# Low levels of a chunked delta rule on TensorE: tiles of 64 rows and columns with block-diagonal factors, 8 products per group in place of 16

## The chip, the cores and the metric

The kernel runs on all 8 cores of one Trainium2 chip. Each core computes one of 8 batch elements and exchanges nothing with the others. The time is that of the slowest core, in microseconds. A core has a matrix engine (TensorE, PE in the profile), a vector engine (VectorE, DVE), a scalar engine (ScalarE, ACT), GpSimd (POOL) and a queue engine (SyncE, SP) that issues the DMA transfers. PE writes its results to PSUM, here 8 banks of 128 partitions by 512 floats, and DVE and ACT copy them from there to SBUF.

## The reference, cut to what matters

One layer of gated delta-rule attention with 32 heads of size 128 over 256 tokens, and two gated feed-forward layers behind it. The time goes mostly to the attention:

```python
q, k, v = (silu(short_conv(h @ w)) for w in (wq, wk, wv))       # 32 heads of 128
g = -exp(A_log) * softplus(h @ f_a @ f_b + dt_bias)              # decay for each token, head and key channel
beta = sigmoid(h @ b_w)
q, k = l2norm(q) * 128 ** -0.5, l2norm(k)
for t in range(256):                                             # for each head
    St = St * exp(g[t])
    err = k[t] @ St
    St = St + beta[t] * outer(k[t], v[t] - err)
    o[t] = q[t] @ St
og = rmsnorm(o * sigmoid(h @ g_a @ g_b)) * onorm_w
x = x + og @ wo
```

## The kernel before, in words

The loop over tokens is replaced by matrix products over chunks of 128 tokens. Two heads are worked on together (a "head pair", index `s`, 16 of them), which gives `CH` = 4 chunks of 128 tokens: two chunks for each of two heads.

Within a chunk, the interactions of tokens are a strictly triangular 128 x 128 matrix, and the kernel needs the inverse of (diagonal + this matrix). Both are built over 7 levels. At level `l`, blocks of `m = 2**l` tokens are joined in pairs, left half and right half. Levels 0 to 4 (`l < LOW`) stay within blocks of `BLK` = 32 tokens, level 5 joins blocks of 32 to 64, level 6 joins 64 to 128. Each level has up to three groups of products on PE:

- `pairs_level(l)` (L442): the weights are `ksuf`, the keys with the decay to the end of their half-block. The moving operand is `kq`, keys and queries, of which the second halves are picked (`halves_of_two`). The results for keys (A) and for queries (B) lie in PSUM bank `AB`. For `l < LOW` it is one product for each of 4 chunks and 4 blocks of 32 tokens. Each has 128 rows (the head size) and 32 weight columns.
- `inverse_p(l)` (L473): P = `low` (level l, transposed) times X, in bank `PB`. For levels 1 to 4 it is again 16 products, with 32 rows and 32 columns.
- `inverse_xt(l)` (L515): (I - P) times the second halves of X transposed, in bank `XTB`; 16 products of the same shape.

`sums(s)` (L406) forms the products q-k, of which only the diagonal is kept, from 16 products as well, and sums of squares for the norms (L412, with 64 weight columns). The level 5 and 6 groups (L446, L451, L478, L484, L495, L520, L526) have their own shapes and are not touched.

Between the groups, DVE takes the results from PSUM. `copy_low` (L1174) writes A and B into `low` where a mask allows it. `one_minus_p` (L1182) writes I - P into `IP_low`. `turn_x` (L1213) transposes the blocks of 32 of X. `level_kq` (L1155) scales `kq` for the next level, and `first_level` (L1199 to L1208) does level 0 of the inverse without PE. ACT copies X back (`copy_xt`, L871), spreads the low result into the full matrix (`spread_x`, `spread_bt`) and copies the high levels. POOL scales `ksuf` (L1391).

The order on every engine is written out by hand in a function `slot`, one for each engine. In a slot `t` an engine works for up to four head pairs at once: projections for `t + 1` (`front`), the start of `t` (`middle`), the levels of `t - 1` (`back`), and state and outputs of `t - 2` and `t - 3` (`outp`, `last`). Every fourth slot also prepares the decays of four more pairs (`ahead`). The engines are in step through semaphores alone. The levels of pair `t - 1` are woven into PE's list between larger products: in the order `pairs_level(1)`, `first_u`, `z_sums`, `inverse_p(1)`, `first_state`, `pairs_level(2)`, `inverse_xt(1)`, `output_product`, `state_k`, `inverse_p(2)` and so on. All products are of 32-bit floats. For each product in the code the profile counts two matmuls and two weight loads, so that 16 products are x32. A form such as 128*32 is that of the weights: 128 rows, 32 columns.

## Time and profile before

| what | us |
|---|---|
| median of 3 runs | 556.41 (553.51 to 559.49) |
| the profiled execution, its time | 553.41 |
| its span on the slowest core (core 6) | 551.6 |
| spans of its 8 cores | 540.9 to 551.6 |
| from about 80 to 492 us of the span | 14 slots of the steady pipeline, and its last stages |
| behind 492 us | the two feed-forward layers |

The span runs from the first to the last instruction of a core. The profile gives the busy time of each engine as a share of it. A busy PE is not PE at its peak, since matmuls overlap: the length of a group of matmuls is best read from its first start to the first start of the next group. PEld is the loading of weights, which overlaps the matmuls. The granted clock of PE is 1.0 at 2.4 GHz and 0.5 at 1.2 GHz.

### The profile page before, as it was taken

Reading aid. Unit: us, or ns where it says so; the run is one execution under the profiler, and the core shown is the slowest. Engines: PE = TensorE matmul, PEld = TensorE weight load, DVE = VectorE, ACT = ScalarE, POOL = GpSimd, SP = SyncE. Lnnn points to the kernel's source line nnn. Section 1 sums busy time; section 2 is a strip of 40 time slices with the busy share of each in tenths; the row PEclk is TensorE's granted clock in tenths of the full one; section 3 lists DMA queues with packets and bytes.
Section 4 is the critical chain, followed back from the end, with each engine's and each line's share of the span. In section 5 each row is a group of like instructions: output and inputs, shape, how many; then the busy total and the mean of one; then the engine's idle time right before and its main releaser. Section 6 shows DMA issues by size and latency. Waiting matters only on the chain. (4 is left out here: it accounts for less than half of the span.)

```text
span 551.6 us, 26179 instructions; the slowest of 8 cores (540.9 to 551.6 us)
## 1 busy us (share of the span) xinstructions
PE 494.4 (90%) x11158; PEld 405.2 (73%) x11158; DVE 385.8 (70%) x1026; ACT 295.7 (54%) x751; POOL 233.7 (42%) x320
## 2 busy tenths in 40 slices
PE   6967999898989998999988989998998998889995
PEld 6755777677767866887877767877786877778883
DVE  1877669897868798778886988886789655133324
ACT  3733556974637569556564787564556442521010
POOL 3053354455464644555645445546365563110000
PEclk9978789999999999799999999999799988898887
DMA  7983011121212111212120211121100000000000
GB/s 213 301 260 102 6 48 41 31 71 32 72 29 87 48 39 31 71 32 71 32 88 25 61 31 60 33 61 32 60 14 22 24 2 4 2 1 1 0 1 19
DMA packets 23395, 29.79 MB, mean 54 GB/s; under 512 B 4656, under 2 KB 15856, under 8 KB 23280
## 3 DMA queue, kind: packets, MB, share of 16 engines
q1 hardware_dynamic: 23280, 28.11, 17.1%
q8 instruction: 89, 1.46, 1.1%
q14 instruction: 26, 0.21, 0.1%
HBM read 27.84 MB, written 0.26 MB: 51 GB/s over the span
## 5 line engine op out<-in xcount | busy, mean ns | idle before, releaser
L1391 POOL TENSOR_TENSOR ksuf<-ksuf,totals 128x256 f32<-128x256 f32 x96 | 68.5, 713 | 168.7 <-PE bank L442 93.4
L1108 DVE SCALAR_TENSOR_TENSOR conv<-bank,conv_all,conv 128x253 f32<-128x253 f32 (+2 forms) x288 | 124.7, 474 | 8.5 <-issue 0.4
L391 PE MATMUL bank<-hT,w_qkv 128*128 128x256 f32 x384 | 101.4, 411 | 0.0
L391 PEld LDWEIGHTS bank<-hT,w_qkv 128*128 128x128 f32 x384 | 73.7, 202 | 11.1
L1155 DVE TENSOR_TENSOR kq<-kq,totals 128x512 f32<-128x512 f32 x96 | 71.2, 742 | 15.2 <-PE bank L446 15.0
L826 ACT ACTIVATE conv<-bank,conv_all 128x256 f32<-128x256 f32 x96 | 40.0, 470 | 39.7 <-PE bank L391 39.2
L442 PE MATMUL bank<-kq,ksuf 128*32 128x32 f32 x2560 | 38.5, 200 | 8.4 <-ACT high L910 4.7
L871 ACT ACTIVATE X_low<-bank 128x64 f32<-128x64 f32 x64 | 14.3, 224 | 58.1 <-PE bank L515 56.3
L515 PE MATMUL bank<-X_low,IP_low 32*32 32x16 f32 x2048 | 30.6, 181 | 12.6 <-issue 7.6
L442 PEld LDWEIGHTS bank<-kq,ksuf 128*32 128x32 f32 x2560 | 29.4, 112 | 16.1 <-issue 13.2
L92 PE MATMUL bank<-ident 128*128 128x128 f32 x178 | 31.4, 325 | 8.1 <-DMA ident<-in_identity 3.8
L1391 POOL TENSOR_TENSOR ksuf<-ksuf,decay 128x256 f32<-128x256 f32 x16 | 19.6, 1228 | 44.2 <-DVE kq L1155 41.8
L515 PEld LDWEIGHTS bank<-X_low,IP_low 32*32 32x32 f32 x2048 | 24.3, 108 | 18.7 <-issue 13.0
L1174 DVE COPY_PREDICATED low<-masks_low,bank 128x128 f32<-128x128 int32 x80 | 27.6, 345 | 14.1 <-PE bank L442 13.9
L1394 POOL TENSOR_TENSOR totals<-totals 128x128 f32<-128x128 f32 (+4 forms) x80 | 36.3, 453 | 0.0
L473 PE MATMUL bank<-X_low,low 32*32 32x16 f32 x2048 | 29.8, 183 | 6.8 <-DVE X_low L1213 5.1
L615 PE MATMUL bank<-w_on,z_T 128*128 128x256 f32 x128 | 34.5, 392 | 1.5 <-issue 1.5
L473 PEld LDWEIGHTS bank<-X_low,low 32*32 32x32 f32 x2048 | 23.6, 110 | 16.0 <-issue 12.5
L92 PEld LDWEIGHTS bank<-ident 128*128 128x128 f32 x178 | 27.5, 229 | 10.4 <-DMA ident<-in_identity 3.8
L1223 DVE SCALAR_TENSOR_TENSOR y_sb<-bank,f_norm,y_sb 128x256 f32<-128x256 f32 x64 | 27.9, 478 | 7.6 <-PE bank L615 6.1
L1213 DVE STREAM_TRANSPOSE X_low<-X_low 128x128 f32<-128x128 f32 x64 | 19.7, 307 | 14.1 <-ACT X_low L871 13.6
L1400 POOL TENSOR_TENSOR kq<-ksuf,decay 128x512 f32<-128x512 f32 x16 | 20.4, 1272 | 19.6 <-ACT ksuf L842 19.6
(162 smaller groups left out, 1028.1 us busy)
## 6 DMA issues: line engine op xcount, KB each, us to landing
w_qkv<-in_w_qkv SPq DMA_DIRECT2D x48, 256.0 KB, 3.7
w_o<-in_wo SPq DMA_DIRECT2D x16, 256.0 KB, 2.7
w<-in_w SPq DMA_DIRECT2D x3, 1024.0 KB, 11.0
g_b<-in_g_b SPq DMA_DIRECT2D x16, 128.0 KB, 2.2
f_b<-in_f_b SPq DMA_DIRECT2D x13, 128.0 KB, 3.6
gate_T<-in_gate SPq DMA_DIRECT2D x1, 704.0 KB, 12.2
up_T<-in_up SPq DMA_DIRECT2D x1, 704.0 KB, 10.8
down_T<-in_down SPq DMA_DIRECT2D x1, 640.0 KB, 10.9
```

Source lines behind the costliest of these rows:

```text
L92: pe.matmul(into[:, 0:P], ident[:, :], ident[:, :], start=True, stop=True)
L391: mm = pe.matmul(projected(i, s)[:, e * S:(e + 1) * S], w_qkv[:, s % 2, i, k, e * HD:(e + 1) * HD], hT[:, k, :], start=(k == 0), stop=(k = ...
L442: mm = pe.matmul(ab_view(l)[c:c + BLK, :, n, :], block_cols(ksuf[:, s % 2, :], n, c // BLK), halves_of_two(kq[:, j, :, n * P + c:n * P + c ...
L473: mm = pe.matmul(PB[rows, n * HB:(n + 1) * HB], low[rows, l, n * BLK:(n + 1) * BLK], halves(X_low[rows, s % 2, 0, n * BLK:(n + 1) * BLK], ...
L515: mm = pe.matmul(XTB[rows, n * HB:(n + 1) * HB], IP_low[rows, l - 1, n * BLK:(n + 1) * BLK], halves(X_low[rows, s % 2, 1, n * BLK:(n + 1) ...
L615: mm = pe.matmul(MB[1][:, n * D:(n + 1) * D], z_T[:, chunk(2 * i + n)], w_on[:, i, :], start=True, stop=True)
L826: op = act.activation(conv[:, i, e * S:(e + 1) * S], projected(i, s)[:, e * S:(e + 1) * S], ACT.Copy, scale=conv_all[:, i, head, TAPS - 1: ...
L1108: op = dve.scalar_tensor_tensor(out=acc, in0=projected(i, s)[:, e * S:(e + 1) * S - back], scalar=conv_all[:, i, head, TAPS - 1 - back:TAP ...
L1155: dve.tensor_tensor(view, view, tot.unsqueeze(1).unsqueeze(3).to_broadcast([P, 2, r, m]), ALU.mult).then_inc(kq_up, 1)
L1223: op = dve.scalar_tensor_tensor(out=y, in0=MB[1][:, n * D:(n + 1) * D], scalar=f_norm[:, 2 * i + n:2 * i + n + 1], in1=y, op0=ALU.mult, op ...
L1391: pool.tensor_tensor(view, view, right.unsqueeze(2).to_broadcast([P, right.shape[1], m]), ALU.mult).then_inc(ks_up, 1)
L1394: pool.tensor_tensor(total(s, l + 1), tot[:, :, 0], tot[:, :, 1], ALU.mult).then_inc(total_up, 1)
```

## The change

- `pairs_level` for `l < LOW`, `inverse_p` and `inverse_xt` for `l < LOW`, and the q-k products in `sums` now work on half chunks of 64 tokens: 8 products of 64 columns in place of 16 of 32. The products of pairs and q-k keep 128 rows; those of the inverse have 64 rows in place of 32.
- A tile of 64 x 64 holds the two blocks of 32 on its diagonal and what lies beside them. `low` and `IP_low` are therefore twice as wide (`CH * HALF` columns), hold zeros beside the blocks, and are written through masks that also leave out the parts beside the blocks (`masks_low` is twice as wide). `AB` takes 256 columns in place of 128.
- `one_minus_p` no longer computes I - P. It copies P through a mask (`masks_p`) into `IP_low`, which starts as the identity. The sign moves into `beta_all`, which is negated; `scaled_v`, `residual`, `first_level`, `minus_P` and `Pm_last` take the sign back, or drop it.
- `first_level` adds the two halves of `low` (level 0) together first, one more operation with a drain.
- `eye_low` is replaced by `masks_p`, `eye_half` is new, and `low_masks` and `IP_low` are larger: about 0.55 MB more are loaded at the start. X itself stays as it is.

```diff
-    low = sb("low", [P, LOW + 2, CH * BLK])
+    low = sb("low", [P, LOW + 2, CH * HALF])
...
-    IP_low = sb("IP_low", [P, LOW - 1, CH * BLK])
+    IP_low = sb("IP_low", [P, LOW - 1, CH * HALF])
...
-        n, i = (CH, HB) if l < LOW else (CH, BLK) if l == LOW else (CH // 2, HALF)
+        n, i = (CH, BLK) if l <= LOW else (CH // 2, HALF)
...
-                    for b, rows in enumerate(blocks):
-                        c = QK + n * BLK
-                        pe.matmul(MB[1][rows, c:c + BLK], block_cols(ksuf[:, s % 2, :], n, b),
-                                  block_cols(q_silu, n, b), start=True, stop=True)
+                    for r in (0, HALF):
+                        c = QK + n * HALF
+                        pe.matmul(MB[1][r:r + HALF, c:c + HALF], ksuf[:, s % 2, n * P + r:n * P + r + HALF],
+                                  q_silu[:, n * P + r:n * P + r + HALF], start=True, stop=True)
...
-                        for c in range(0, P, BLK):
-                            mm = pe.matmul(ab_view(l)[c:c + BLK, :, n, :], block_cols(ksuf[:, s % 2, :], n, c // BLK),
-                                           halves_of_two(kq[:, j, :, n * P + c:n * P + c + BLK], m), start=True, stop=True)
+                        for r in (0, HALF):
+                            mm = pe.matmul(ab_view(l)[r:r + HALF, :, n, :], ksuf[:, s % 2, n * P + r:n * P + r + HALF],
+                                           halves_of_two(kq[:, j, :, n * P + r:n * P + r + HALF], m), start=True, stop=True)
...
-                        for b, rows in enumerate(blocks):
-                            mm = pe.matmul(PB[rows, n * HB:(n + 1) * HB], low[rows, l, n * BLK:(n + 1) * BLK],
-                                           halves(X_low[rows, s % 2, 0, n * BLK:(n + 1) * BLK], 1 << l, 0),
+                        for r in (0, HALF):
+                            mm = pe.matmul(PB[r:r + HALF, n * HB:(n + 1) * HB], low[r:r + HALF, l, n * HALF:(n + 1) * HALF],
+                                           halves(X_low[r:r + HALF, s % 2, 0, n * BLK:(n + 1) * BLK], 1 << l, 0),
                                            start=True, stop=True)
...
-                        for b, rows in enumerate(blocks):
-                            mm = pe.matmul(XTB[rows, n * HB:(n + 1) * HB], IP_low[rows, l - 1, n * BLK:(n + 1) * BLK],
-                                           halves(X_low[rows, s % 2, 1, n * BLK:(n + 1) * BLK], 1 << l, 1),
+                        for r in (0, HALF):
+                            mm = pe.matmul(XTB[r:r + HALF, n * HB:(n + 1) * HB],
+                                           IP_low[r:r + HALF, l - 1, n * HALF:(n + 1) * HALF],
+                                           halves(X_low[r:r + HALF, s % 2, 1, n * BLK:(n + 1) * BLK], 1 << l, 1),
                                            start=True, stop=True)
...
-                    dve.scalar_tensor_tensor(out=halves(IP_low[:, l - 1, :], m, 0),
-                                             in0=PB[:, 0:CH * HB].rearrange("p (r m) -> p r m", m=m), scalar=-1.0,
-                                             in1=eye_low[:, l - 1, :].rearrange("p (r m) -> p r m", m=m), op0=ALU.mult,
-                                             op1=ALU.add).then_inc(p_ready, 1)
+                    out = halves(IP_low[:, l - 1, :], m, 0).rearrange("p (n two r) m -> p n two r m", n=CH, two=2)
+                    src = PB[:, 0:CH * HB].rearrange("p (n r m) -> p n r m", n=CH, m=m).unsqueeze(2)
+                    mask = masks_p[:, l - 1, :].rearrange("p (n two r m) -> p n two r m", n=CH, two=2, m=m)
+                    dve.copy_predicated(out, mask, src.to_broadcast(list(out.shape))).then_inc(p_ready, 1)
...
-                dve.scalar_tensor_tensor(out=by_chunk(first_y[:, 0, :]), in0=by_chunk(low[:, 0, :]), scalar=-1.0, in1=scale,
-                                         op0=ALU.mult, op1=ALU.mult)
+                first = low[:, 0, :].rearrange("p (n two i) -> p n two i", n=CH, two=2)
+                dve.tensor_tensor(by_chunk(first_y[:, 1, :]), first[:, :, 0, :], first[:, :, 1, :], ALU.add)
+                dve.drain()
+                dve.tensor_tensor(by_chunk(first_y[:, 0, :]), by_chunk(first_y[:, 1, :]), scale, ALU.mult)
...
-            dve.tensor_scalar(beta_all[:, :, :], beta_th[:, :, :].rearrange("p n h -> p h n"), 0.5, 0.5, ALU.mult,
+            dve.tensor_scalar(beta_all[:, :, :], beta_th[:, :, :].rearrange("p n h -> p h n"), -0.5, -0.5, ALU.mult,
                               ALU.add).then_inc(beta_done, 1)
```

The order of the engines' lists stays; the groups change their form. On PE, in the middle of a slot, there stood before (x16 counts the products of the code):

```order
L473 MATMUL bank<-X_low,low 32x16 x16
L565 MATMUL bank<-u_tok,k_tok 128x128 x2
L442 MATMUL bank<-kq,ksuf 32x2x16 x16
L515 MATMUL bank<-X_low,IP_low 32x16 x16
L615 MATMUL bank<-w_on,z_T 128x256 x2
```

and at the same place there stands now:

```order
L475 MATMUL bank<-X_low,low 64x16 x8
L568 MATMUL bank<-u_tok,k_tok 128x128 x2
L444 MATMUL bank<-kq,ksuf 64x2x32 x8
L517 MATMUL bank<-X_low,IP_low 64x16 x8
L618 MATMUL bank<-w_on,z_T 128x256 x2
```

The neighbours (first_state, output_product) keep their places and shapes. On DVE, at the start of a pair's levels, there stood from `scaled_v` to `copy_low(1)` in a slot with `ahead`:

```order
L1142 TENSOR_TENSOR r_tok<-bank,rho 128x512
L1199 SCALAR_TENSOR_TENSOR first_y<-low,gamma 128x128
L1202 STREAM_TRANSPOSE first_y<-first_y 128x128
L1204 TENSOR_TENSOR first_y<-first_y,gamma 128x128
L1206 TENSOR_TENSOR X_low<-X_low,first_y 128x128
L1208 STREAM_TRANSPOSE X_low<-X_low 128x128
L1092 TENSOR_SCALAR expx<-expx 128x1024
L1174 COPY_PREDICATED low<-masks_low,bank 128x2x32x2
```

and there stands now:

```order
L1145 SCALAR_TENSOR_TENSOR r_tok<-bank,rho 128x512
L1204 TENSOR_TENSOR first_y<-low 128x128
L1206 TENSOR_TENSOR first_y<-first_y,gamma 128x128
L1208 STREAM_TRANSPOSE first_y<-first_y 128x128
L1210 TENSOR_TENSOR first_y<-first_y,gamma 128x128
L1212 TENSOR_TENSOR X_low<-X_low,first_y 128x128
L1214 STREAM_TRANSPOSE X_low<-X_low 128x128
L1095 TENSOR_SCALAR expx<-expx 128x1024
L1178 COPY_PREDICATED low<-masks_low,bank 128x2x64x2
```

One operation has come in ahead of the first level (L1204), and the masked copy has twice the elements.

## Rows read from the trace of the kernel before

**Rows 1.** The page's busy times: us (share of the span) xinstructions, by engine.
```profile
PE 494.4 (90%) x11158; PEld 405.2 (73%) x11158; DVE 385.8 (70%) x1026; ACT 295.7 (54%) x751; POOL 233.7 (42%) x320
```

**Rows 2.** Stretch: length, busy of PE, PEld, DVE, ACT, POOL, granted clock, DMA share, GB/s.
```profile
80.00:492.00 412.00, 377.87 (x9728) 308.48 (x9727) 312.60 (x836) 249.05 (x640) 200.78 (x272) 0.97 0.14 41
```

**Rows 3.** Groups of PE lines, 80 to 490 us: busy, mean ns | idle before, its enders.
```profile
L442 PE MATMUL bank<-kq,ksuf 128*32 128x32 f32 x2240 | 33.5, 199 | 6.0 <-ACT high L910 4.4 <-issue 1.4
L515 PE MATMUL bank<-X_low,IP_low 32*32 32x16 f32 x1824 | 27.0, 180 | 9.8 <-issue 6.9 <-DVE IP_low L1182 1.4
L473 PE MATMUL bank<-X_low,low 32*32 32x16 f32 x1824 | 26.3, 182 | 5.8 <-DVE X_low L1213 4.7 <-issue 1.1
...
L412 PE MATMUL bank<-ones,prods 128*64 128x8 f32 x448 | 17.5, 212 | 1.3 <-issue 1.3
...
L406 PE MATMUL bank<-q_silu,ksuf 128*32 128x32 f32 x448 | 7.7, 209 | 1.8 <-issue 1.8
```

**Rows 4.** The page's GB/s over 40 slices of the span, and PE's instruction queue.
```profile
GB/s 213 301 260 102 6 48 41 31 71 32 72 29 87 48 39 31 71 32 71 32 88 25 61 31 60 33 61 32 60 14 22 24 2 4 2 1 1 0 1 19
...
q8 instruction: 89, 1.46, 1.1%
```

**Rows 5.** Timeline of PE in one slot: start, busy us, line, shapes, number of matmuls.
```profile
239.29 0.47 PE L442 MATMUL bank<-kq,ksuf 128*32 128x32 f32 x32
239.68 0.71 PE L556 MATMUL bank<-r_tok,X 128*128 128x128 f32 x4
240.32 0.64 PE L603 MATMUL bank<-ones,z_sq 128*64 128x8 f32 x16
240.90 0.44 PE L473 MATMUL bank<-X_low,low 32*32 32x16 f32 x32
241.26 0.71 PE L565 MATMUL bank<-u_tok,k_tok 128*128 128x128 f32 x4
...
242.29 0.44 PE L515 MATMUL bank<-X_low,IP_low 32*32 32x16 f32 x32
...
251.12 1.11 PE L412 MATMUL bank<-ones,prods 128*64 128x8 f32 x32
252.16 0.38 PE L473 MATMUL bank<-X_low,low 32*32 32x16 f32 x24
...
254.86 0.64 PE L446 MATMUL bank<-kq,ksuf 128*32 128x64 f32 x16
255.43 0.44 PE L515 MATMUL bank<-X_low,IP_low 32*32 32x16 f32 x32
```

**Rows 6.** Timeline of PE in the slot before it, with an idle time and its ender.
```profile
219.68 0.44 PE L473 MATMUL bank<-X_low,low 32*32 32x16 f32 x32 [1.54 <-DVE X_low L1213]
...
223.07 0.66 PE L406 MATMUL bank<-q_silu,ksuf 128*32 128x32 f32 x32
223.65 1.88 PE L412 MATMUL bank<-ones,prods 128*64 128x8 f32 x32
```

**Rows 7.** Busy times and granted clock of that slot, as in Rows 2.
```profile
209.00:234.00 25.00, 22.49 (x580) 18.61 (x578) 18.75 (x48) 17.88 (x45) 12.74 (x17) 0.86 0.15 48
```

**Rows 8.** Groups of DVE lines, 80 to 490 us: busy, mean ns | idle before.
```profile
L1174 DVE COPY_PREDICATED low<-masks_low,bank 128x128 f32<-128x128 int32 x70 | 24.1, 345 | 11.2 <-PE bank L442 11.0 <-issue 0.2
...
L1182 DVE SCALAR_TENSOR_TENSOR IP_low<-bank,eye_low 128x64 f32<-128x64 f32 x57 | 12.5, 220 | 17.0 <-PE bank L473 16.8
...
L1230 DVE TENSOR_TENSOR r<-r_tok,bank 128x256 f32<-128x256 f32 x15 | 6.1, 409 | 0.0
...
L1127 DVE TENSOR_TENSOR low<-bank,eye_blocks 128x128 f32<-128x128 f32 x14 | 3.9, 280 | 0.0
```

**Rows 9.** Timeline of DVE ahead of the level 1 groups of PE.
```profile
239.04 0.29 DVE L1204 TENSOR_TENSOR first_y<-first_y,gamma 128x128 f32<-128x128 f32 x1
239.41 0.29 DVE L1206 TENSOR_TENSOR X_low<-X_low,first_y 128x128 f32<-128x128 f32 x1
...
240.01 0.41 DVE L1174 COPY_PREDICATED low<-masks_low,bank 128x128 f32<-128x128 int32 x1
```

More of the change, by code:

```diff
@@ L918, in spread_bt @@
                     op = act.activation(BT[rows, s % 4, :].rearrange("p (n i) -> p n i", n=CH)[:, :, rows],
[L919 removed]
+                                        low[rows, LOW + s % 2, :].rearrange("p (n two i) -> p n two i", n=CH, two=2)[:, :, b % 2, :],
+                                        ACT.Copy)
                 op.then_inc(bt_full, 1)
```

43 lines of the change are left out of this document (21 added, 22 removed).

## The prediction, made before the result was known

> **What bounds the kernel now.** I read the page's busy line first. TensorE (PE) is busy 90% of the span, VectorE (DVE) 70%, ScalarE (ACT) 54%, GpSimd (POOL) 42% [rows 1]. Then the stretch from 80 to 492 us, in which the 16 head pairs run as a pipeline of slots some 26 us long: of its 412 us PE is busy 377.87, so it idles 34.1, while DVE is busy 312.60, ACT 249.05 and POOL 200.78 [rows 2]. PE's program is one fixed list, and nothing else is so close to full: what PE has to do, plus 34 us of gaps, is the time. Who ends those gaps stands in the groups of lines for PE. Five lines of small products carry 12.5 us in which PE waited for nothing but its own next instruction ("issue": 1.4 + 6.9 + 1.1 + 1.3 + 1.8), and only 4.7 + 4.4 + 1.4 us are waits for a result of DVE or ACT [rows 3]. The rest is scattered, or lies in the list's start and end. PE's instructions come in over a DMA queue of their own, 89 packets with 1.46 MB [rows 4]. So two things can move the time: the length of PE's groups, and how fast PE is fed with instructions.
>
> **The small groups today.** The change touches 14 groups of products in each of 16 head pairs: five of pairs (L442), four of P (L473), four of X times I - P (L515) and the q-k diagonal (L406), 224 in all. Each is 16 products; the profile counts 2 matmuls and 2 weight loads for each, so a group is x32. I measure a group from its first start to the first start of the next one. In the timeline L442 takes 0.39 us (239.29 to 239.68) and L473 0.36 (240.90 to 241.26). L515 is busy for the same 0.44 as L473, so I give both 0.37, and I give L406, which has the form of L442, its 0.39 [rows 5]. L442 uses 128 rows and L473 uses 32, at nearly the same price: rows of a tile hardly count. Sixteen products stand on four tiles of 32 columns, so each tile runs 8 matmuls one behind the other, while the four tiles overlap.
>
> **What a group costs after.** There are 8 products, x16 matmuls, on two tiles of 64 columns: again 8 matmuls one behind the other on each tile. What matters is therefore how long one matmul with its load keeps a tile of 64 columns. The trace has that form: L603 and L412 (128*64). L603, x16 on two tiles, takes 0.58 us (240.32 to 240.90), and L412, x32 on two tiles, 1.04 (251.12 to 252.16) [rows 5]. The difference is 0.46 us for 16 matmuls, 8 on each tile, so 58 ns on one tile. L603 is the shape that every changed group will have: x16, two tiles, 64 weight columns. It streams only 8 columns, where the new pairs and q-k groups stream 64. For that the nearest row is L446: x16 on two tiles, 64 columns streamed with 32 weight columns, 0.57 us [rows 5]. I take it that load and stream overlap within a tile, so that the longer decides; both come to nearly the same. (If the longer stream came on top, by L446's 0.57 against L442's 0.39, it would be 0.18 more for each of 96 groups, 17 us.) I take 0.58 for the six groups with 128 rows and, as groups of 32 rows run 0.02 shorter than those of 128, 0.56 for the eight of the inverse. That is +0.19 us for each of the 224 groups, or **+42.6 us** of PE time. Bounds: +0.17 (38) if the 64-row form ends sooner, +0.21 (47) if the inverse needs the full 0.58.
>
> The Trainium skill ("TensorE: Matmul & The Clock Gate", section "LDWEIGHTS (loading the stationary operand)") says that a load's time goes by its columns over 1.2 and not by its rows. An estimate from it: 53 ns against 27 for each of 8, so +0.21 a group and +47 us in all; the row of L603 against L442 agrees in sign and nearly in size.
>
> **At the lower clock.** From 209 to 234 us the granted clock has a mean of 0.86, since for a part of it it is at 1.2 GHz (0.5) in place of 2.4 [rows 7]. In that part, L412 is busy for 1.88 us in place of 1.11, so 0.39 more for each 16 matmuls, and L406 for 0.66 where L442 has 0.47 at the full clock, 0.19 more [rows 5, 6]. A changed group so pays 0.20 more there. The mean clock is 0.97 in the pipeline [rows 2], so 6% of it at the lower level, about 13 groups; the start has more. I add **+3 us**.
>
> **Feeding PE.** Each step loses 112 products, and with them 224 matmuls and 224 loads: 7,168 of the 22,316 matmuls and loads in the page [rows 1], 32%. A changed group asks for 32 instructions in 0.57 us, where it asked for 64 in 0.37 to 0.39. The 12.5 us of issue gaps lie in just these groups. I take **-10 us**, between 0 (they would stay) and -12.5.
>
> **Waits for others.** PE grows by 2.7 us in a slot, so what comes from elsewhere is sooner ready in its terms. The 4.7 us for X_low are such waits [rows 3]: at 219.68 PE had idled 1.54 us for it [rows 6]. The 4.4 us for ACT's high end ahead of the level 0 pairs and follow groups that don't change, so they stay. Of the 21.6 us that are left of the gaps after the issue part I take **-7 us**, from 0 to all of it.
>
> **DVE.** It gets longer too. A masked copy (L1174) handles 256 elements in place of 128: the step from 128 to 256 elements is 280 to 409 ns (L1127, L1230), so +0.13 for each of five, and +0.13 for the q-k diagonal. P's four writes (L1182, 220 ns for 64 elements) become masked copies of 128, whose price is 345 now: +0.13 at most, +0.06 at the least if the 280 of L1127 holds. The first level gets one more operation of 128 elements with a drain, 0.37 from start to start (239.04 to 239.41) [rows 9]. In all it is 1.4 to 1.7 us a head pair [rows 8], against 2.7 on PE. Where DVE hands over to PE, at level 1, the masked copy ends at 240.42 [rows 9] and PE starts L473 at 240.90 [rows 5]: 0.48 us in reserve. Between the last hand-over from PE and this point DVE gains about 0.9 us (q-k, one P, masked copies 0 and 1, the added operation) and PE five groups, 0.95: the reserve stays. Within a level, P's write comes between PE's P group and its X group, behind 0.13 more of DVE and covered by a pairs group that is 0.19 longer. I add **+1 us**; without this cover it would be 0.3 a slot, 5 us. ACT and POOL get no more to do. The loads of the start grow by about 0.55 MB of constants, read only at the first level 0; I take 0 us, and 2 if they were awaited, at the 301 GB/s of the second slice [rows 4].
>
> **Sum.** 42.6 + 3 - 10 - 7 + 1 = +29.6. The profiled execution has a span of 551.6 us and a time of 553.4; the median of the runs before is 556.4, 0.5% above it. Against its own time the sum gives **583 us**, 5% slower.
>
> **Rivals.**
> 1. *PE's gaps swallow more.* If all 34.1 us of gaps gave way, the sum would be 42.6 + 3 - 34.1 = +11.5, so 565 us. Against it: 4.4 us of them hang on ACT between unchanged groups, and each step has its own chain P, X, transpose, which gets longer as well. For it: PE's idle time is scattered over many small waits. It is the floor as long as a group costs 0.58.
> 2. *The time goes by the number of matmuls (faster).* One matmul of L442 lasts 199 ns [rows 3], and a group of 32 takes 0.39, so some 0.19 is what it takes to start all 32 [rows 5]. If half the matmuls halved that, each group would win 0.10, 22 us in all, and with the 10 us of issue gaps the time would be 521. It decides where a matmul keeps a 64-column tile no longer than one of L442 keeps its 32-column tile. Against it speaks the 58 ns from L603 and L412, a direct row for the form. The Trainium skill ("TensorEngine Tiling (Array Packing)", section "Instruction Overhead") states an overhead per matmul that makes one column as long as 60, and by that rule this rival would win.
> 3. *More time at the lower clock, or DVE as the bound.* At 219.68 PE had idled 1.54 us [rows 6], and in the window around it the mean clock is 0.86 [rows 7]. If longer, thinner groups brought one such stretch of 3 to 4 us into each of 13 slots, at half speed it would cost 1.7 us each, 22 us: 605. DVE adds its 5 us: 610. If the longer stream of the pairs came on top, it would be 17 more. For it: PE streams fewer columns in a us after the change. Against it: PE idles less, and over the pipeline the clock is at 0.97 now [rows 2].
> 4. *No change.* It needs the +42.6 to be about 30 to 35 in truth and all the gaps to give way.
>
> **How the numbers follow.** Forecast (572 to 596): 0.66. Rival 1 (562 to 572): 0.10. Rival 3 (over 596): 0.12. Rival 2: 0.06. Rival 4: 0.06. The predicted time is that of the likeliest, 583. The range, 565 to 606, takes in the floor of rival 1 and the top of rival 3 at its price, and leaves out rivals 2 and 4 and the tails. About 1% is what a measurement of this kernel can tell from no change. Faster by over 1%: 0.06 (rival 2). Within 1%: 0.06 (rival 4). Slower: 0.88.
>
> **What would show it.** In the profile after, a changed group should run 0.55 to 0.58 us from its start to the next one's, with x16; if it shows 0.28 or less, rival 2 is true, and the prediction is wrong at its root. The issue gaps of the small groups should fall from 12.5 us to under 4. The idle time of PE from 80 us to the end of the pipeline should fall from 34 to about 17; if it falls to nearly nothing, rival 1. The granted clock should stay near 0.97 in the pipeline; below 0.93 it is rival 3. DVE should be busy 20 to 28 us longer in all, and its hand-over at level 1 should not become a wait of PE.

## The result and the profile after

| | median us | runs | ratio to before, 95% interval |
|---|---|---|---|
| before | 556.72 | 4, 553.51 to 559.49 | |
| changed | 592.86 | 4, 591.43 to 600.98 | 1.0651 (1.0553 to 1.0749) |

The changed kernel is 36.1 us slower. 583 was predicted, so the time lies inside the range of 565 to 606, 10 us above the point. The profiled execution took 600.98 us, 8 us above the median of its kernel, because two of its cores spent long stretches at the lower clock; where I want the change without that I read its cores 0 and 2. The two profiled executions lie 47.6 us apart (600.98 and 553.41), which is the 36.1 plus these 8.1 and the 3.3 by which the one before lay under its own median. In some executions, whatever the kernel, cores of one die run some per cent longer at a lower granted clock; where that happened to cores 0 to 3, I compare cores 4 to 7.

The page's busy line of the changed kernel and PE's instruction queue (packets, MB, share), which answer to [rows 1, 4]:

```profile
PE 554.4 (93%) x7574; PEld 462.8 (77%) x7574; DVE 418.0 (70%) x1042; ACT 296.9 (50%) x751; POOL 228.2 (38%) x320
...
q8 instruction: 61, 1.00, 0.7%
```

PE does 32% fewer instructions and is busy 60 us longer, a part of it because core 1 ran at a mean clock of 0.902 and core 6 before at 0.942. The number of matmuls is not what the time goes by. The spans and clocks of some cores:

```profile
core 0: 576.6 us, clock 0.951
core 1: 599.2 us, clock 0.902
core 2: 578.4 us, clock 0.942
...
core 6: 593.4 us, clock 0.917
```

The cores run the same program and split by their clock: 22.6 us between cores 0 and 1. Before, the mean clock of core 6 was 0.942 as well, at 551.6 us.

The PE timeline of core 2 of the changed kernel at the full clock answers to [rows 5]; start, busy us, line, shapes, count, and in brackets idle time and who ended it:

```profile
285.50 0.69 PE L444 MATMUL bank<-kq,ksuf 128*64 128x64 f32 x16
286.12 0.71 PE L559 MATMUL bank<-r_tok,X 128*128 128x128 f32 x4
286.77 0.64 PE L606 MATMUL bank<-ones,z_sq 128*64 128x8 f32 x16
288.22 0.64 PE L475 MATMUL bank<-X_low,low 64*64 64x16 f32 x16 [0.81 <-DVE low L1178]
288.79 0.71 PE L568 MATMUL bank<-u_tok,k_tok 128*128 128x128 f32 x4
289.43 0.69 PE L444 MATMUL bank<-kq,ksuf 128*64 128x64 f32 x16
290.05 0.64 PE L517 MATMUL bank<-X_low,IP_low 64*64 64x16 f32 x16
290.62 1.13 PE L618 MATMUL bank<-w_on,z_T 128*128 128x256 f32 x4
```

From start to next start the pairs group takes 0.62 us (285.50 to 286.12, and 289.43 to 290.05), P 0.57 (288.22 to 288.79), X times I - P 0.57 (290.05 to 290.62). These stood at 0.39, 0.36 and 0.37 [rows 5]. And a wait has come in that wasn't there: ahead of L475, the hand-over at level 1, PE idles 0.81 us for DVE's masked copy. The waits of PE on core 2 (total us, times, longest):

```profile
PE bank L475 <- DVE low L1178: 11.6, 12, 1.7
PE bank L444 <- ACT high L912: 4.4, 13, 0.3
...
PE bank L517 <- DVE IP_low L1189: 2.9, 4, 1.9
```

The 12.5 us of "issue" in the small groups of [rows 3] are gone. The wait for ACT's high end is the same 4.4. The wait for `IP_low` (2.9) was 3.5 over the whole span of core 6 before. The 11.6 us are new: before, this wait was 0.5 us there.

The next table is my own sum over one core's trace: the time from the first start of each group to the first start of the next group, added up by kind of group. Such a time takes in the gaps inside a group and the idle time behind it. The hand-over wait at level 1 therefore falls to the sums of squares `z_sq`, which stand just ahead of it. The last column counts the groups of these columns that began at 1.2 GHz. What the columns leave out is the start of the span, the last products of the pipeline behind the last small group (some 24 us), and the feed-forward layers.

| kernel, core | span | clock | P (64) | X (64) | pairs (80) | q-k (16) | z_sq (16) | other groups | at 1.2 GHz |
|---|---|---|---|---|---|---|---|---|---|
| before, 0 | 540.9 | 0.956 | 27.7 | 36.1 | 40.7 | 9.8 | 9.1 | 313.9 | 36 |
| after, 0 | 576.6 | 0.951 | 39.0 | 38.2 | 55.4 | 9.1 | 18.0 | 310.6 | 40 |
| after, 1 | 599.2 | 0.902 | 41.5 | 42.0 | 58.1 | 9.1 | 18.5 | 325.1 | 93 |

Core 0 against core 0 has the same clock and shows the bare change: changed groups 141.7 against 114.3, +27.4; the hand-over +8.9; all other work -3.3; 2.7 in the start and behind the last small group; together +35.7. Core 1 is 22.6 us longer than core 0; in these columns it is 24.0 us, with 53 more groups at the lower clock. Core 0 is one core of eight: over all of them the mean span goes from 547.2 to 584.5 us, the changed groups from 113.5 to 146.6 (+33.1, their lower clock included) and `z_sq` from 9.4 to 18.4 (+9.0).

### The profile page after: what moved, and what is told of

It reads as the page before. It is cut to its first block and busy times, and to the rows that moved or that the text cites. A ratio compares the mean times of both kernels' runs of the same rounds, so it can differ in the third digit from the quotient of the medians.

```text
span 599.2 us, 19044 instructions; the slowest of 8 cores (576.6 to 599.2 us)
## 1 busy us (share of the span) xinstructions
PE 554.4 (93%) x7574; PEld 462.8 (77%) x7574; DVE 418.0 (70%) x1042; ACT 296.9 (50%) x751; POOL 228.2 (38%) x320
## 5 line engine op out<-in xcount | busy, mean ns | idle before, releaser
L1397 POOL TENSOR_TENSOR ksuf<-ksuf,totals 128x256 f32<-128x256 f32 x96 | 75.9, 791 | 215.3 <-PE bank L444 147.6
L444 PE MATMUL bank<-kq,ksuf 128*64 128x64 f32 x1280 | 61.5, 244 | 5.9 <-ACT high L912 4.7
L1159 DVE TENSOR_TENSOR kq<-kq,totals 128x512 f32<-128x512 f32 x96 | 62.6, 652 | 6.2 <-PE bank L448 4.8
L444 PEld LDWEIGHTS bank<-kq,ksuf 128*64 128x64 f32 x1280 | 50.1, 152 | 13.9 <-issue 11.7
L475 PEld LDWEIGHTS bank<-X_low,low 64*64 64x64 f32 x1024 | 39.7, 150 | 26.2 <-DVE low L1178 13.0
L475 PE MATMUL bank<-X_low,low 64*64 64x16 f32 x1024 | 45.9, 220 | 15.0 <-DVE low L1178 11.3
L1178 DVE COPY_PREDICATED low<-masks_low,bank 128x256 f32<-128x256 int32 x80 | 43.5, 544 | 21.8 <-PE bank L444 21.6
L829 ACT ACTIVATE conv<-bank,conv_all 128x256 f32<-128x256 f32 x96 | 40.1, 472 | 34.1 <-PE bank L393 33.7
L517 PE MATMUL bank<-X_low,IP_low 64*64 64x16 f32 x1024 | 46.5, 221 | 1.2 <-DVE IP_low L1189 1.1
L1189 DVE COPY_PREDICATED IP_low<-masks_p,bank 128x128 f32<-128x128 int32 x64 | 21.3, 332 | 35.9 <-PE bank L475 35.5
L517 PEld LDWEIGHTS bank<-X_low,IP_low 64*64 64x64 f32 x1024 | 40.2, 152 | 6.8 <-issue 1.8
L618 PE MATMUL bank<-w_on,z_T 128*128 128x256 f32 x128 | 40.9, 449 | 0.0
L1397 POOL TENSOR_TENSOR ksuf<-ksuf,decay 128x256 f32<-128x256 f32 x16 | 13.5, 845 | 44.7 <-DVE kq L1159 41.3
L1419 POOL TENSOR_TENSOR f_norm<-f_arg,powers 128x4 f32<-128x4 f32 x16 | 16.1, 1006 | 32.0 <-DVE f_arg L1252 32.0
```

The source lines that it names most:

```text
L444: mm = pe.matmul(ab_view(l)[r:r + HALF, :, n, :], ksuf[:, s % 2, n * P + r:n * P + r + HALF], halves_of_two(kq[:, j, :, n * P + r:n * P + ...
L475: mm = pe.matmul(PB[r:r + HALF, n * HB:(n + 1) * HB], low[r:r + HALF, l, n * HALF:(n + 1) * HALF], halves(X_low[r:r + HALF, s % 2, 0, n * ...
L517: mm = pe.matmul(XTB[r:r + HALF, n * HB:(n + 1) * HB], IP_low[r:r + HALF, l - 1, n * HALF:(n + 1) * HALF], halves(X_low[r:r + HALF, s % 2, ...
L618: mm = pe.matmul(MB[1][:, n * D:(n + 1) * D], z_T[:, chunk(2 * i + n)], w_on[:, i, :], start=True, stop=True)
L829: op = act.activation(conv[:, i, e * S:(e + 1) * S], projected(i, s)[:, e * S:(e + 1) * S], ACT.Copy, scale=conv_all[:, i, head, TAPS - 1: ...
L1159: dve.tensor_tensor(view, view, tot.unsqueeze(1).unsqueeze(3).to_broadcast([P, 2, r, m]), ALU.mult).then_inc(kq_up, 1)
```

## The experiments

The texts on record ahead of the runs name five theories. Theory 1: the greater length of the groups carries most of the 36 us, and the later hand-over from DVE at level 1 the next part. Theory 2: it is DVE's longer work that costs the time, and PE only waits for it. Theory 3: DVE's growth is hidden, as the prediction had it. The first series splits the change into its parts to tell these apart. The clock came in only behind it, as theory 4: behind PE's new idle time the granted clock falls to 1.2 GHz, and the time at that level separates the runs. Theory 5: part of the late hand-over is DVE and POOL slowing each other down.

### DVE's part alone

From the changed kernel, the three kinds of small groups go back to 16 products of 32 columns; the q-k products stay at 64, and all of DVE's work stays as changed.

```diff
-                        for r in (0, HALF):
-                            mm = pe.matmul(PB[r:r + HALF, n * HB:(n + 1) * HB], low[r:r + HALF, l, n * HALF:(n + 1) * HALF],
-                                           halves(X_low[r:r + HALF, s % 2, 0, n * BLK:(n + 1) * BLK], 1 << l, 0),
+                        for b, rows in enumerate(blocks):
+                            at = n * HALF + b % 2 * BLK
+                            mm = pe.matmul(PB[rows, n * HB:(n + 1) * HB], low[rows, l, at:at + BLK],
+                                           halves(X_low[rows, s % 2, 0, n * BLK:(n + 1) * BLK], 1 << l, 0),
...
```

> All groups of pairs and of the inverse are 16 products of 32 columns again, as before; the wide low and IP_low, the masked copies of 256 and 128 elements, the added operation of first_level and the q-k diagonal stay as after the change. Theory 1 (the groups' length on PE carries most of the change's 36 us, and the hand-over from DVE at level 1 the next part): the groups take 0.39 and 0.37 us again, the wait of inverse_p for the masked copy stays at 5 to 11 us, issue gaps come back to about 12 us, time 562 to 570. Theory 2 (it is the longer work of DVE that costs the time, PE only waits for it): 582 to 593. Theory 3 (DVE's growth is hidden, as the prediction had it): 556 to 560.

Measured: 583.62 us, ratio 1.0516 (1.0423 to 1.0609), far above the 562 to 570 of theory 1 and inside the 582 to 593 of theory 2. PE's groups are what they were before (but for the q-k products), and most of the time is lost all the same. Groups of lines on the slowest core, 5 (busy, mean ns | idle before, its enders):

```profile
L520 PE MATMUL bank<-X_low,IP_low 32*32 32x16 f32 x2048 | 32.4, 187 | 12.2 <-DVE IP_low L1191 6.3 <-issue 3.4
L477 PE MATMUL bank<-X_low,low 32*32 32x16 f32 x2048 | 30.9, 187 | 15.5 <-DVE low L1180 12.1 <-DVE X_low L1221 3.4
```

Two waits for DVE, 12.1 and 6.3 us, where the whole span of core 6 before had 0.5 for `low` and 3.5 for `IP_low`. And the mean clock of the 8 cores is 0.901 to 0.928. DVE's changed work alone, which I had put at 1 us, costs 5.2%, some 29 us.

### The pairs alone, and the inverse alone

The same diff applied to the inverse only (pairs stay at 64), and to the pairs only (inverse stays at 64).

> As dve_only, but pairs of levels 0 to 4 are 8 products of 64 columns. Theory 1: L444's group takes 0.62 us in place of 0.39, 80 groups, so up to 18 us over dve_only, less the part of level 1 that falls into PE's wait for DVE (4 us), and some issue gaps less: 574 to 584. Theory 2: within 4 us of dve_only. If the count of matmuls decided, it would be 8 to 15 us below dve_only.

> As dve_only, but P and X groups of levels 1 to 4 are 8 products of 64 rows and 64 columns. Theory 1: 128 groups of 0.57 in place of 0.37 us, 26 us over dve_only, less 5 to 8 us of issue gaps that vanish with the instructions: 580 to 590. Theory 2: within 4 us of dve_only. If the count of matmuls decided, it would be 10 to 20 us below dve_only.

Measured: pairs alone 567.12 us, ratio 1.0217 (1.0138 to 1.0296), and the inverse alone 630.11 us (620.66 to 634.36). Theory 1 had 574 to 584 and 580 to 590, and theory 2 wanted both within 4 us of the 583.62 of DVE's part alone. They lie 16.5 us under it and 46.5 over it, so neither theory holds as it stands. On the lengths, 80 pairs groups would cost 18 us and 128 inverse groups 26; against the 554.46 of the kernel before on that chip these kernels, each with DVE's part in it, show 13 and 76. That the pairs alone come out under DVE's part alone is near the 8 to 15 us that the count of matmuls would have given, but their groups are longer, not shorter (57.9 us for 80, by the second table below, in place of 46.4); what gets shorter is other work. The inverse alone is even slower than the full change with which it shares its inverse groups. The clock tells them apart. Windows from 85 to 460 us on core 5 (length, PE, PEld, DVE, ACT, POOL, clock, DMA share, GB/s), first with the inverse alone:

```profile
85.00:460.00 375.00, 354.17 (x6110) 292.03 (x6110) 284.58 (x705) 207.38 (x521) 159.05 (x221) 0.86 0.14 42
```

and with the pairs alone:

```profile
85.00:460.00 375.00, 350.22 (x7554) 285.33 (x7552) 318.16 (x794) 228.43 (x582) 177.58 (x250) 0.96 0.15 44
```

PE idles about as much in both, 21 and 25 us, but the clock is 0.86 against 0.96. The PE timeline of the inverse alone, on core 5, shows what happens at the hand-over:

```profile
337.22 0.64 PE L607 MATMUL bank<-ones,z_sq 128*64 128x8 f32 x16
338.81 0.64 PE L476 MATMUL bank<-X_low,low 64*64 64x16 f32 x16 [0.96 <-DVE low L1179]
...
341.13 1.04 PE L518 MATMUL bank<-X_low,IP_low 64*64 64x16 f32 x16
...
344.95 1.04 PE L476 MATMUL bank<-X_low,low 64*64 64x16 f32 x16
```

After 0.96 us of idle time, the groups of 0.64 us turn into 1.04 within 2.5 us. In this kernel the level then stays low through several levels of the pair: from 338 to 356 us the mean clock is 0.54.

### Without the added operation

The added first-level operation and its drain go, and level 0 of the inverse reads only the first half of `low`.

```diff
-                dve.tensor_tensor(by_chunk(first_y[:, 1, :]), first[:, :, 0, :], first[:, :, 1, :], ALU.add)
-                dve.drain()
-                dve.tensor_tensor(by_chunk(first_y[:, 0, :]), by_chunk(first_y[:, 1, :]), scale, ALU.mult)
+                dve.tensor_tensor(by_chunk(first_y[:, 0, :]), first[:, :, 0, :], scale, ALU.mult)
```

> The changed kernel without the added operation of first_level: level 0 of the inverse reads only the first half of low, so the part of the blocks in the second half of each 64 rows is left out of level 0's inverse. If the hand-over at level 1 is on the path (theory 1), 12 to 16 slots get 0.37 us back: 587 to 589, and the wait of inverse_p for the masked copy falls from 11 us to about 6. If it is hidden: 592 to 593, and the wait stays.

Measured: 569.92 us (569.54 to 570.77), ratio 1.0299 (1.025 to 1.0347), far under the 587 to 589 that theory 1 gave it. By the medians that is 23 us less than the changed kernel (3.5% by the ratios), for 16 operations of 0.37 us, 6 us of DVE. The wait at the hand-over is nearly gone:

```profile
PE bank L475 <- DVE low L1178: 2.4, 3, 1.6
```

2.4 us in place of 11.6. The `z_sq` groups take 10.4 us in place of 18.0. The other 15 us I put down mostly to the clock, which no run held fixed: cores 0.944 to 0.978 against 0.902 to 0.951.

### Where DVE loses the 0.8 us

The timeline of DVE and POOL in the changed kernel, core 2, ahead of the wait at 288.22:

```profile
282.44 0.41 DVE L1159 TENSOR_TENSOR kq<-kq,totals 128x256 f32<-128x256 f32 x1
282.77 0.73 DVE L1178 COPY_PREDICATED low<-masks_low,bank 128x256 f32<-128x256 int32 x1
283.03 0.85 POOL L1397 TENSOR_TENSOR ksuf<-ksuf,decay 128x256 f32<-128x256 f32 x1 [2.78 <-DVE kq L1159]
283.31 1.10 DVE L1159 TENSOR_TENSOR kq<-kq,decay 128x512 f32<-128x512 f32 x1
...
286.41 0.75 DVE L1212 TENSOR_TENSOR X_low<-X_low,first_y 128x128 f32<-128x128 f32 x1
...
287.48 0.69 DVE L1178 COPY_PREDICATED low<-masks_low,bank 128x256 f32<-128x256 int32 x1
```

and the same place in the kernel before, core 6:

```profile
236.44 0.42 DVE L1155 TENSOR_TENSOR kq<-kq,totals 128x256 f32<-128x256 f32 x1
236.78 0.45 DVE L1174 COPY_PREDICATED low<-masks_low,bank 128x128 f32<-128x128 int32 x1
237.01 0.73 DVE L1155 TENSOR_TENSOR kq<-kq,decay 128x512 f32<-128x512 f32 x1
237.03 1.41 POOL L1391 TENSOR_TENSOR ksuf<-ksuf,decay 128x256 f32<-128x256 f32 x1 [2.81 <-DVE kq L1155]
```

From the first of these operations to the end of `copy_low(1)` it was 3.98 us (236.44 to 240.42 [rows 9]); now it is 5.73 (282.44 to 288.17). That is +1.75. The prediction had 0.9, with the q-k and one P write ahead of this stretch in it; what lies inside it was priced at 0.63 (0.13 + 0.13 + 0.37). In both kernels `kq` on DVE and `ksuf` on POOL run at the same time. Before, DVE's `kq` started first and took 0.73, and POOL's `ksuf` 1.41. Now the longer masked copy pushes `kq` behind POOL's start, POOL takes 0.85 and `kq` 1.10. The X_low addition takes 0.75 where it took 0.29, beside another operation of POOL (L1397, 286.28 to 287.02). The masked copies of levels 0 and 1 take 0.73 and 0.69 where I had counted 0.45 + 0.13 and 0.41 + 0.13. This is not POOL's doing: the one at 287.48 has no operation of POOL beside it. To test the part that POOL has, DVE's `level_kq(0)` goes ahead of `copy_low(0)`:

```diff
-                if middle:
-                    copy_low(0, m)
...
                 if middle:
                     level_kq(0, m)
+                    copy_low(0, m)
```

> The changed kernel with DVE's level_kq(0) ahead of copy_low(0), so that it starts before POOL's multiplication by the decays, as it did before the change; both get slower when they overlap (1.0 in place of 0.75 us on DVE). Theory 5 (part of the late hand-over is DVE and POOL slowing each other down): PE's wait for the masked copy falls from 11 us to 5 to 8, level_kq(0) is back at about 0.75 us, and with it less time at the low clock: 575 to 588. If the order doesn't matter: 590 to 595.

Measured: 592.46 us, ratio 1.0688 (1.0597 to 1.0779), by these times no gain, where theory 5 had 575 to 588. The mechanism was there (core 5: a line of waits, then two groups of DVE lines):

```profile
PE bank L475 <- DVE low L1178: 5.2, 7, 1.4
```

```profile
L1159 DVE TENSOR_TENSOR kq<-kq,decay 128x512 f32<-128x512 f32 x16 | 11.0, 688 | 0.9 <-PE bank L444 0.9
...
L1212 DVE TENSOR_TENSOR X_low<-X_low,first_y 128x128 f32<-128x128 f32 x16 | 5.1, 316 | 1.2
```

`kq` takes 688 ns in place of 1001, the addition 316 in place of 605, and the wait is 5.2 us in place of 11.3, all on core 5. The spans of cores 4 to 7 show what the whole times do not:

```profile
core 6: 581.6 us, clock 0.925
core 7: 564.8 us, clock 0.958
```

Cores 4 and 5 have 571.3 and 572.8 us at 0.937 and 0.938. In the changed kernel these four had 578.3, 582.0, 593.4 and 578.7 at 0.917 to 0.942: each is now 7 to 14 us shorter. The clock is hardly better, and in the stretch from 85 to 460 us of core 5 it is lower (0.95 against 0.97); what has gone is idle time of PE, 11.4 us there in place of 21.3. So the later hand-over has a price of its own, and less of it did not bring the clock back.

### Filling PE's idle time

If the idle time ahead of L475 brings the clock down, then dummy products in that place, which use up time and compute nothing that is used, should make the kernel faster. Two 128x128 products of the identity into a bank that is free there, ahead of `inverse_p(1)`:

```diff
                 if back:
+                    keep_warm(pe, 2, XB, ident)
                     inverse_p(1, b)
```

and three of them in the kernel with DVE's part alone:

> The changed kernel with 2 dummy products of 128 x 128 on PE (0.55 us) ahead of inverse_p(1), where PE idles for the masked copy. They add PE work and take no wait away. Theory 4 (new: in the runs so far the granted clock falls to the 1.2 GHz level within 2 us behind this idle time, and the time at that level is what separates the runs): the time at the low level between 85 us and the end of the pipeline falls from 24 to 65 us a core to under 20, and the kernel gets faster although it does more: 573 to 584. Theory 1 without the clock: 592 to 600, since the dummies fill the wait or come on top.

> dve_only with 3 dummy products (0.75 us) at the same place. Theory 4: dve_only's 29 us over the kernel before are the clock (48 to 72 us at the low level a core in the pipeline), so the time falls from 584 to 556 to 566. Theory 2 (the longer work of DVE is on the path all the way): 582 to 590.

I compare cores 4 to 7. The changed kernel with dummy products has spans of 568.7, 561.3, 561.1 and 569.1 us at clocks 0.970 to 0.982 there, where it had 578 to 593 at 0.917 to 0.942. DVE's part alone: 555.3 to 568.2 at 0.950 to 0.970, where it had 570.6 to 581.6 at 0.901 to 0.920. The times of whole executions (medians 594.21 and 577.31) lie over the 573 to 584 and 556 to 566 expected and scatter too far for a ratio. PE got more work, and each of these cores became faster, by 4 to 32 us. The idle time is filled but not shortened by this, so the gain goes with the clock. Most telling is the inverse alone with three dummy products:

> inverse64 with 3 dummy products (0.75 us) ahead of inverse_p(1). inverse64 took 630 us and had 102 to 133 us of each core's pipeline at the low clock. Theory 4: these go, to under 30 us, and the time falls by 35 to 50 us, to 575 to 595. If its length came from the groups themselves, it stays over 615.

Measured: 583.47 us, ratio 1.0536 (1.0483 to 1.0588), as expected, against 630.11 without them (1.136 by the medians, on another chip): 47 us, with 48 products that compute nothing. The window of core 5 has the clock at 0.98 where it was 0.86:

```profile
85.00:460.00 375.00, 359.42 (x6914) 295.23 (x6910) 318.36 (x786) 227.04 (x577) 174.62 (x243) 0.98 0.14 43
```

### What the change costs without clock and hand-over

Now both cures together: the order of `kq_first`, the two dummy products, and six more ahead of `inverse_p(3)` in every fourth slot, for waits like the 1.54 us of [rows 6], behind which the clock fell [rows 7].

```diff
+                if back and t % GROUP == GROUP - 1:
+                    keep_warm(pe, 6, XB, ident)
                 if back:
                     inverse_p(3, b)
```

> The changed kernel with level_kq(0) ahead of copy_low(0) on DVE, 2 dummy products ahead of inverse_p(1), and 6 dummy products (1.35 us) ahead of inverse_p(3) in every fourth slot, where PE idles while ACT computes decays. Theory 4 (the low clock behind PE's idle times): less than 10 us a core at the low level between 85 us and the end of the pipeline on a die that is not disturbed, spans of 558 to 566 there. What is then left over the kernel before, 12 to 20 us, is the groups' greater length on PE. Theory 1 alone: 585 or more.

> pairs64 with the same three additions as after_both. It has the smaller part of the longer groups (80 of 0.62 in place of 0.39 us) and the full work of DVE. Theory 4: 5 to 12 us under pairs64, so 553 to 562, about the kernel before. Otherwise 565 or more.

> The kernel before with 6 dummy products (1.35 us) ahead of inverse_p(3) in every fourth slot, where PE idles 1.5 us for X_low and behind which most of its falls to the low clock lie. Theory 4: 4 to 10 us of low clock less a core, 1 to 5 us less time, ratio 0.990 to 0.998. If the dummies only displace work: 1.000 to 1.006.

| kernel | median us | ratio to before |
|---|---|---|
| changed, both cures | 568.95 | 1.0278 (1.0229 to 1.0328) |
| pairs alone, both cures | 551.19 | 0.9984 (0.9944 to 1.0023) |
| before, the six dummy products only | 549.67 (12 runs) | 0.9921 (0.9887 to 0.9954) |

With both cures the changed kernel has a clock of 1.00 in the pipeline on core 5 (first fence, a window), and only 0.6 us of waits at the hand-over on its slowest core, 4 (second fence, a group of PE lines from 85 to 480 us):

```profile
85.00:460.00 375.00, 366.53 (x5948) 306.50 (x5948) 308.38 (x788) 228.62 (x579) 174.77 (x247) 1.00 0.14 42
```

```profile
L475 PE MATMUL bank<-X_low,low 64*64 64x16 f32 x874 | 35.1, 209 | 0.6 <-DVE low L1181 0.6
```

It is still 2.8% slower than before. I put that rest down to the longer groups, net of what they give back. The same sum over groups as above:

| kernel, core | span | clock | P | X | pairs | q-k | z_sq | other | at 1.2 GHz |
|---|---|---|---|---|---|---|---|---|---|
| before, 0 | 540.9 | 0.956 | 27.7 | 36.1 | 40.7 | 9.8 | 9.1 | 313.9 | 36 |
| DVE's part alone, 0 | 573.9 | 0.914 | 26.6 | 32.9 | 46.4 | 8.9 | 19.4 | 333.2 | 95 |
| pairs alone, 0 | 562.4 | 0.951 | 25.3 | 25.2 | 57.9 | 8.6 | 18.6 | 322.7 | 41 |
| inverse alone, 5 | 618.7 | 0.851 | 45.7 | 47.1 | 43.4 | 10.5 | 20.4 | 346.4 | 165 |
| no added operation, 0 | 560.7 | 0.966 | 37.8 | 37.9 | 55.4 | 8.6 | 10.4 | 304.8 | 27 |
| changed, both cures, 5 | 559.5 | 0.988 | 37.3 | 36.6 | 53.9 | 8.2 | 9.1 | 309.9 | 3 |
| pairs alone, both cures, 0 | 548.5 | 0.979 | 24.3 | 26.8 | 57.0 | 8.4 | 9.3 | 317.5 | 14 |
| before, six dummy products, 5 | 531.0 | 0.968 | 26.2 | 29.2 | 41.1 | 11.1 | 9.7 | 309.4 | 23 |

In the changed kernel with both cures the P and X groups take 37.3/64 = 0.58 and 36.6/64 = 0.57 us, gaps included: nothing is left between them. The last row has 107.6 us in the four changed kinds against 136.0 here, 28.4 less, but its core 5 is the fastest of eight whose spans are 531.0 to 554.1. Over all eight cores the means are 114.0 and 137.1. So the price of the 64-wide groups is 23 us, or a little more, as on average 38 groups of the kernel with six dummy products were at 1.2 GHz and 10 of the other. The medians of the two kernels lie 19.3 apart. With the pairs alone most of it is given back. Against core 0 before, the pairs groups take 17 us more, the X groups 11 less and the P groups 2 less, and PE no longer waits for its next instruction ahead of P and X, where core 0 before had 1.1 and 7.6 us of "issue": 25.2/64 = 0.39 us each where they had taken 36.1/64 = 0.56 with their gaps. The dummy products in the kernel before win 0.8%. That kernel has the lowest median of the three, 1.5 us under the pairs alone with both cures, which these intervals do not tell apart.

### The opposite direction

If 64 weight columns cost more time than two times 32, then the groups that had 64 columns all along should be faster in 32. From the kernel before, the sums of squares (L412 and L603) as 32-column tiles with twice as many products:

```diff
-                    for r in (0, HALF):
-                        mm = pe.matmul(MB[1][r:r + HALF, n * GAP:(n + 1) * GAP], z_sq[:, n * P + r:n * P + r + HALF],
+                    for b, rows in enumerate(blocks):
+                        mm = pe.matmul(MB[1][rows, n * GAP:(n + 1) * GAP], block_cols(z_sq, n, b),
                                        ones[:, :], start=True, stop=True)
```

> The kernel before with the opposite of the change for the sums of squares (L412, L603): tiles of 32 columns in place of 64, 32 and 16 products in place of 16 and 8. Theory 1 (a tile is kept as long as its load has columns): L412's group falls from 1.04 to about 0.66 us and L603's from 0.58 to 0.39, 9 us of PE in all, less 1 to 3 us of new issue gaps: 544 to 549 against 554. If the count of matmuls decided: 562 to 570.

Measured: 563.66 us, ratio 1.0164 (1.0028 to 1.03): slower, not the 544 to 549 expected, and in the range that the count of matmuls would have given (562 to 570). PE's timeline on core 7:

```profile
220.22 0.44 PE L603 MATMUL bank<-ones,z_sq 128*32 128x8 f32 x32
220.59 0.44 PE L473 MATMUL bank<-X_low,low 32*32 32x16 f32 x32
...
232.47 0.65 PE L412 MATMUL bank<-ones,prods 128*32 128x8 f32 x54
...
234.60 0.26 PE L412 MATMUL bank<-ones,prods 128*32 128x8 f32 x10 [1.48 <-issue]
```

The group is as short as expected: L603 takes 0.37 us (220.22 to 220.59) for the work that took 0.58. The price of columns holds. But L412 asks for 64 instructions of each kind in one go and runs dry in the middle, for 1.48 us. The waits for PE's own next instruction have grown everywhere:

```profile
PE bank L515 <- issue: 9.9, 12, 2.1
PE bank L473 <- issue: 5.9, 6, 1.5
PE bank L442 <- issue: 5.0, 8, 2.1
```

On core 7 before they were 7.5, 0.8 and 3.1. So the count of matmuls has a part in the time, but through the gaps and not through the length of a group. Small tiles are quick to compute and slow to feed; what one side gives the other takes.

## Why the prediction was right or wrong

- **Length of a changed group, +42.6 us: right.** 0.58 and 0.56 were predicted; L475 and L517 take 0.57, L408 0.52 and L444 0.62. Weighted, that is 0.23 x 80 + 0.20 x 128 + 0.13 x 16 = 46 us. L444 loads 64 columns and streams 64, and is a little longer than either row that I took it from. But L408 has the same form and takes 0.52, so the two counts alone do not explain the 0.62; what does stays open. The estimate of +47 us from the Trainium skill ("TensorE: Matmul & The Clock Gate", section "LDWEIGHTS (loading the stationary operand)") agrees with the 46.
- **Rival 2, faster by fewer matmuls: dead.** Half the matmuls, each on twice the columns, and a group of 0.57 in place of 0.37. The rule of the Trainium skill ("TensorEngine Tiling (Array Packing)", section "Instruction Overhead"), by which this rival would have won, is not borne out by this form; it is the same in `narrow_sums`, where twice the matmuls took 0.37 in place of 0.58.
- **Feeding PE, -10 us: right in kind, too small.** I counted only the gaps that the profile marks "issue". Gaps inside a group, and before its next one, have no mark. At its bare length (0.38) the 224 groups before would take 85 us and took 114.3, 29 in excess, of which some 3 are the lower clock: 26. After, at 0.62, 0.57 and 0.52, they would take 131 and took 141.7, 11 in excess, with 6 from the lower clock: 5. So 21 us gave way, not 10. The instruction queue moves 1.00 MB in place of 1.46.
- **Other waits, -7 us: too large.** All other groups together give 3.3 us back (core 0).
- **DVE and the hand-over at level 1, +1 us: wrong, and the cause of the new wait.** The step that failed is "Between the last hand-over from PE and this point DVE gains about 0.9 us ... and PE five groups, 0.95: the reserve stays." The part of DVE's stretch that I had priced at 0.63 us grew by 1.75. Some 0.8 of it is that I took `kq` and the X_low addition at their old lengths and not with POOL beside them at the new time. Some 0.3 is the masked copies: I took +0.13 for twice the elements, and at levels 0 and 1 it is +0.28, with or without POOL (at levels 2 to 4 it is 0.14). The 0.48 us in reserve became a wait of 0.8 in most slots: +8.9 us on core 0. The 5 us that I had priced as the other case were for P's write inside a level, where no wait was added (2.9 us against 3.5).
- **The lower clock, +3 us: wrong in size on the slow cores.** The price of a group was well taken: at 1.2 GHz a changed one was to cost 0.19 + 0.20 = 0.39 more than an old one, and P groups take 0.97 from start to start there where the old ones took 0.55, so 0.42 more. What failed is the count, "about 13 groups": on core 0 it was 18 changed groups, but on core 1 it was 45, and 48 others with them (22 on core 0 before). The sign that I had named for rival 3, a clock below 0.93 in the pipeline, stands on cores 1 and 6 (0.91 from 80 to 510 us), and on the others it is 0.93 to 0.96. The argument against rival 3 that "PE idles less" was true of the sum (23.5 us of 430 on core 2, by the window from 80 to 510 us, for 34.1 of 412 [rows 2]) and missed the place: the wait of 0.8 us ahead of a row of small groups was new. The timeline of the changed kernel's core 6 shows the step down:

```profile
263.55 0.71 PE L559 MATMUL bank<-r_tok,X 128*128 128x128 f32 x4
264.19 0.64 PE L606 MATMUL bank<-ones,z_sq 128*64 128x8 f32 x16
265.64 0.64 PE L475 MATMUL bank<-X_low,low 64*64 64x16 f32 x16 [0.82 <-DVE low L1178]
266.21 0.71 PE L568 MATMUL bank<-u_tok,k_tok 128*128 128x128 f32 x4
266.86 1.12 PE L444 MATMUL bank<-kq,ksuf 128*64 128x64 f32 x16
267.91 1.04 PE L517 MATMUL bank<-X_low,IP_low 64*64 64x16 f32 x16
268.88 2.07 PE L618 MATMUL bank<-w_on,z_T 128*128 128x256 f32 x4
```

```profile
258.00:266.00 8.00, 7.18 (x126) 5.66 (x128) 7.47 (x17) 3.48 (x11) 3.01 (x4) 1.00 0.18 51
266.00:280.00 14.00, 14.00 (x150) 11.94 (x150) 6.10 (x17) 4.10 (x11) 3.50 (x6) 0.53 0.01 1
```

  A wait of 0.82 us, 1.2 us of work, and for nearly all of the next 14 us the clock is at 1.2 GHz, with PE never idle: small groups are busy for 1.04 us in place of 0.64, L618 for 2.07 in place of 1.13. In other slots the same wait is followed by no fall.
- **DVE's busy time, +20 to 28 us: a little low.** It is +32.2 (418.0 against 385.8 [rows 1]). Half of it, 15.9 us, is the masked copies of `low` (43.5 in the page after against 27.6), for which I had 10.
- **Sum.** For the profiled cores 0 at equal clock: 27.4 + 8.9 - 3.3 + 2.7 (start, end, rounding) = 35.7, where the prediction's 29.6 had 35.6 for the changed groups (42.6 + 3 - 10), +1 for the hand-over and -7 for the rest. The changed groups cost 8 us less than their terms, and the hand-over 8 more; that the sum came near is luck in part, these two errors against each other. By the means of all eight cores the changed groups cost 33.1 and the hand-over 9.0, which is nearer for the first and as far off for the second. The clock of single cores comes on top of it, and the slowest core sets the time. The step of rival 3 that did happen is a lower clock, on some cores and behind DVE's wait. Whether the thinner groups have a part in it is not settled: with nearly the same wait, the inverse alone had 165 groups at 1.2 GHz and DVE's part alone 95.

What the runs leave open: how much of the 29 us of DVE's part alone is wait and how much clock, in fixed shares; why the pairs alone keep their clock better (0.951) than DVE's part alone (0.914), and the inverse alone worse (0.851), with nearly the same hand-over wait; and why `kq_first`, with half of the wait, kept hardly a better clock. That the gaps marked "issue" are PE's instructions coming too late is argued from their coming and going with the number of products; no run shows it directly. That POOL's work beside DVE is what lengthens DVE's operations is read from the timelines and from the order changed in `kq_first`; no run took POOL's work away. Why the masked copies of levels 0 and 1 grew by more than the others is open too.

## What to carry to other kernels

In this kernel the time of a group of small products goes by how many weight columns each tile gets, times the products per tile, and not by their number or their rows alone; but count as well what it costs to feed them, all gaps and not only those that carry a mark. When an edit lengthens a vector engine's work, look for the hand-over with the least reserve, and price each operation with the engines that will run beside it at its new time. Where a clock falls behind a wait, a few products that compute nothing, put into the wait, can win more than the wait itself: 47 us for the inverse alone, whose wait was 13. In the kernel as it was they won 0.8%.

## What the runs showed of the hardware that was not expected

- 16 matmuls on two tiles of 64 columns take 0.57 us and 32 on four tiles of 32 columns 0.37. With 128 rows and 64 columns streamed, 16 matmuls on two tiles take 0.62 us for the pairs (L444) and 0.52 for q-k (L408), though both have the same form.
- The granted clock fell to 1.2 GHz behind waits of only 0.8 to 1 us, and the engine worked on at that level for up to 20 us. One core of the changed kernel was 22.6 us longer than another, with 53 more groups at that level, some 0.4 each.
- Where DVE's `kq` and POOL's `ksuf` run at the same time, which of the two takes longer goes with which started first: 0.73 and 1.41 us in one order, 1.10 and 0.85 in the other.
- A masked copy of 256 elements in place of 128 takes 0.73 in place of 0.45 us at level 0, and 0.69 in place of 0.41 at level 1, the latter with no operation of POOL beside it.
- In dense small groups PE idles with nothing that it waits for in the profile, for 1.48 us inside one group of 64 matmuls, though its instruction queue is in use for only 1.1% of the span.
